# A graph kernel on one core: two of four source columns looked up on the engines, and 18 dense chunks finished later

## The diff under test

Two of the four source columns of each chunk are no longer gathered by GpSimd: their degrees are looked up by TensorE four chunks ahead, go through the rsqrt steps of VectorE with the destinations' and are copied into `d_all`. The one-hot rows of VectorE become sign codes: ScalarE computes Sign(row - i*128 - p + 0.5) over 768 columns instead of 512, and the table is stored as halved differences between neighbouring rows, so that the sum over sign codes telescopes to the wanted entry. The product takes 48 multiplications of a chunk instead of 32. The dense pass still makes x1 for all 49 chunks, but runs the two layers, the second norm and the store of the output for the first 31 only; the x1 rows of the last 18 go into a second table `x1m` too, and their layers run in a new pass between the sums and the messages. The wait of GpSimd for the output stores moves to just ahead of the output scatters.

```diff
+LS = 2
+LW = (TPC + LS) * P
+AHEAD = 4
+NOW = CH - 18
...
+                if n.late():
+                    dst_ap, parts = x_chunk(n.n, x1m)
+                    act.dma_start(dst_ap, x_in[0:parts, n.slot, :]).then_inc(d_st1m[n.slot], 16)
...
+                if c.n < CH:
+                    act.wait_ge(q_row[c.slot], rows_landed(c))
+                    if c.n + AHEAD >= 2:
+                        act.wait_ge(q_look, c.n + AHEAD - 1)
+                    else:
+                        for i in range(2):
+                            act.wait_ge(d_st[i], 16 * ((NOW - 1 - i) // 2 + 1))
+                    for i in range(LQ):
+                        ins = act.activation(l_hot[c.slot][:, i, looked(c)], l_row[:, c.slot, looked(c)], ACT.Sign,
+                                             bias=step_r[:, i:i + 1])
+                    ins.then_inc(q_hot, 1)
...
+            def dense_late(c):
+                g, o = c.back(2), c.back(4)
+                if o.late():
+                    act.wait_ge(d_out, o.n + 1)
+                    dst_ap, parts = x_chunk(o.n, out)
+                    act.dma_start(dst_ap, outb[0:parts, o.two, :]).then_inc(d_st[o.two], 16)
+                if c.late():
+                    act.wait_ge(d_zT, c.n - 1)
+                    act.wait_ge(d_c, 4 * (c.n - 1))
+                    for i in range(2):
+                        act.wait_ge(d_T, 2 * c.n + i + 1)
+                        act.activation(xT[:, c.two, i * 512:(i + 1) * 512], ps_xT[:, i, :], ACT.Copy).then_inc(d_Ts, 1)
+                    if c.n + 4 < CH:
+                        load_late(c.n + 4)
+                if g.late():
+                    act.wait_ge(d_z, g.n + 1)
+                    act.wait_ge(d_s2, g.n)
+                    act.activation(sq[:, 1, :], ps_z[g.two], ACT.Square).then_inc(d_sq2, 1)
+                if c.late():
+                    for q in range(4):
+                        i, half = divmod(q, 2)
+                        act.wait_ge(d_c, 4 * c.n + q + 1)
+                        if q == 0:
+                            act.wait_ge(d_o, c.n)
+                        act.activation(cT[0:HC, half * FREE + i * 512:half * FREE + (i + 1) * 512], ps[0:HC, 2 + half, :],
+                                       ACT.Gelu, bias=bc1[:, 0:1]).then_inc(d_cg, 1)
+                    act.wait_ge(d_o, c.n + 1)
+                    act.wait_ge(d_z, c.n - 1)
+                    act.activation(zT[:, c.two, :], ps_xT.rearrange("p a b -> p (a b)"), ACT.Gelu,
+                                   bias=bc2[:, 0:1]).then_inc(d_og, 1)
+
+            each_chunk(dense_late, 4, 4, NOW)
...
+            for a in range(2):
+                for g in range(LQ):
+                    pe.matmul(ps_step[a][:, g // 2, g % 2, :], step_d[:, :], parts[:, g, a, :], start=True, stop=False)
+                    mm = pe.matmul(ps_step[a][:, g // 2, g % 2, :], (step_n if g else step_p)[:, :], parts[:, (g - 1) % LQ, a, :],
+                                   start=False, stop=True)
+            mm.then_inc(q_step, 1)
+            pe.wait_ge(q_step, 3)
+
+            def look(b, tiles):
+
+                for t in tiles:
+                    for g in range(LQ):
+                        for a in range(2):
+                            mm = pe.matmul(ps_look[b.slot][t], l_hot[b.slot][:, g, t * P:(t + 1) * P], steps[:, g, a, :],
+                                           start=g == 0 and a == 0, stop=g == LQ - 1 and a == 1)
+                return mm
...
+                if -AHEAD <= b.n < CH:
+                    pe.wait_ge(q_hot, b.n + AHEAD + 1)
+                if b.real():
+                    if b.n + AHEAD >= 2:
+                        pe.wait_ge(q_sel, b.n + AHEAD - 1)
+                    mm = look(b, range(TPC))
+                    if not b.back(-AHEAD).real():
+                        mm.then_inc(q_look, 1)
                 if d.real():
                     pe.wait_ge(q_f, d.n + 1)
-                    if d.after(2):
-                        pe.wait_ge(q_v, 6 * (d.n - 1))
+                    if d.n >= 1:
+                        pe.wait_ge(q_v, 6 * (d.n - 1) + 5)
                     for t in range(TPC):
-                        mm = pe.transpose(ps_ag[d.slot][:, t * D:(t + 1) * D], fsum[:, d.slot, t * P:(t + 1) * P],
-                                          ident[0:D, 0:D])
-                    mm.then_inc(q_fT, 1)
-                if b.real():
-                    pe.wait_ge(q_hot, b.n + 1)
-                    if b.after(2):
-                        pe.wait_ge(q_sel, TPC * (b.n - 1))
-                    for t in range(TPC):
-                        for g in range(LQ):
-                            for a in range(2):
-                                mm = pe.matmul(ps_look[b.slot][t], l_hot[:, b.slot, g, t * P:(t + 1) * P], parts[:, g, a, :],
-                                               start=g == 0 and a == 0, stop=g == LQ - 1 and a == 1)
-                    mm.then_inc(q_look, 1)
-
-            each_chunk(sums_pass, 2, 3)
+                        mm_t = pe.transpose(ps_ag[:, t * D:(t + 1) * D], fsum[:, d.slot, t * P:(t + 1) * P], ident[0:D, 0:D])
+                    mm_t.then_inc(q_fT, 1)
+                if b.back(-AHEAD).real():
+                    if b.n + AHEAD >= 1:
+                        pe.wait_ge(q_sel, b.n + AHEAD)
+                    look(b, range(TPC, TPC + LS)).then_inc(q_look, 1)
...
+                if -AHEAD <= d.n < CH:
+                    dve.wait_ge(q_sel, d.n + AHEAD + 1)
+                if c.real():
+                    dve.wait_ge(q_pow, RS * (d.n + AHEAD))
+                    dve.wait_ge(g_d[c.n % 4], 16 * (TPC - LS) * (c.n // 4 + 1))
+                    dve.tensor_copy(d_all[:, c.n * TPC:c.n * TPC + LS], rstds[other][:, 2 * TPC:ew]).then_inc(q_put, 1)
                 root_step(1)
...
-                if m.real():
-                    dve.wait_ge(q_look, m.n + 1)
-                    for t in range(TPC):
-                        dve.scalar_tensor_tensor(l_sel[:, t, :], iota_cf[:, 0:LC], lcol[:, m.n * TPC + t:m.n * TPC + t + 1],
-                                                 ps_look[m.slot][t], ALU.is_equal, ALU.mult,
-                                                 accum_out=evars[other][:, TPC + t:TPC + t + 1]).then_inc(q_sel, 1)
+                if -AHEAD <= m.n < CH:
+                    dve.wait_ge(q_look, m.n + AHEAD + 1)
+                    for t in range(TPC + LS):
+                        n, at_col = (m.n, lcol) if t < TPC else (m.n + AHEAD, scol)
+                        if not 0 <= n < CH:
+                            continue
+                        tile = n * TPC + t % TPC
+                        ins = dve.scalar_tensor_tensor(l_sel[t], iota_cf[:, 0:LC], at_col[:, tile:tile + 1],
+                                                       ps_look[m.slot][t], ALU.is_equal, ALU.mult,
+                                                       accum_out=evars[other][:, TPC + t:TPC + t + 1])
+                    ins.then_inc(q_sel, 1)
...
-                    for i in range(LQ):
-                        ins = dve.tensor_scalar(l_hot[:, c.slot, i, :], l_row[:, c.slot, :], iota_r[:, i:i + 1],
-                                                None, ALU.is_equal)
-                    ins.then_inc(q_hot, 1)
...
+                b, g, h = c.back(1), c.back(2), c.back(3)
+                rstd, dv, tmp = drstd[:, 0, J:2 * J], dvar[:, J:2 * J], dnw[:, J:2 * J]
+
+                def root_steps(first, last):
+                    if h.late():
+                        for k in range(first, last + 1):
+                            rsqrt_step(k, rstd, dv, tmp, m_pow, RS * (h.n - NOW))
+
+                if h.late():
+                    dve.wait_ge(d_s2, h.n + 1)
+                    dve.tensor_scalar(dv, dsum[:, 2, :], 1.0 / D, EPS, ALU.mult, ALU.add).then_inc(m_v, 1)
+                    dve.wait_ge(m_v, h.n - NOW + 1)
+                    dve.wait_ge(d_out, h.n)
+                root_steps(1, 2)
+                if b.late():
+                    s = b.two
+                    dve.wait_ge(d_og, b.n + 1)
+                    dve.scalar_tensor_tensor(zT[:, s, :], xT[:, s, :], 2.0, zT[:, s, :], ALU.mult, ALU.add
+                                             ).then_inc(d_zT, 1)
+                root_steps(3, 5)
+                if g.late():
+                    dve.wait_ge(d_sq2, g.n + 1)
+                    dve.tensor_reduce(dsum[:, 2, :], col3(sq[:, 1, :]), AX.X, ALU.add).then_inc(d_s2, 1)
+                root_steps(6, RS)
+                if h.late():
+                    s = h.two
+                    dve.wait_ge(m_pow, RS * (h.n - NOW + 1))
+                    dve.wait_ge(d_st[s], 16 * h.uses)
+                    dve.tensor_tensor(col3(outb[:, s, :]), col3(ps_z[s]), wide(rstd, J, D), ALU.mult
+                                      ).then_inc(d_out, 1)
+
+            each_chunk(dense_late, 4, 3, NOW)
...
-                    pool.wait_ge(g_d[c % 4], 16 * TPC * (c // 4))
```

(183 more changed lines are left out.)

143 lines of the change are left out of this document (76 added, 67 removed).

## The computation

```python
deg = ones(N).at[src].add(1); dinv = rsqrt(deg)
y = segment_sum((dinv[src] * dinv[dst])[:, None] * x[src], dst, N) + (dinv * dinv)[:, None] * x
x1 = layernorm(x + y)
h = gelu(concat([x1[src], x1[dst], edge_attr]) @ W_m1 + b_m1)
boxes = segment_sum(gelu(h @ W_m2 + b_m2), dst, N)
c = gelu(concat([x1, boxes], 1) @ W_c1 + b_c1)
x2 = x1 + gelu(c @ W_c2 + b_c2)
out = layernorm(x1 + x2)
```

## The kernel as it stood

| what | value |
|---|---|
| median time | 1619.78 us |
| time of the profiled execution | 1622.44 us |
| its span | 1620.8 us |
| TensorE busy | 1008.6 us (62%) |
| VectorE busy | 1141.8 us (70%) |
| ScalarE busy | 698.0 us (43%) |
| GpSimd busy | 1209.5 us (75%), 1188 instructions |
| first and last piece of GpSimd's gathers of source x1 rows among the longest pieces of the chain | 1104.67 and 1341.39 us |
| first output scatter among them | 1356.55 us |
| mean granted TensorE clock | 0.848 of full speed |

### One profiled run, no edit

One profiled execution on the slowest core, in us unless ns is written; L12 is line 12 of the kernel. 1 busy time (PEld: TensorE's weight loads), 2 busy tenths in 40 slices (PEclk: granted clock), 3 DMA queues, 4 the chain that ended last, 5 costly groups with the idle time before them and its releaser, 6 DMA issues. The chain is left out here.

```text
span 1620.8 us, 23487 instructions
## 1 busy us (share of the span) xinstructions
PE 1008.6 (62%) x5753; PEld 600.2 (37%) x5753; DVE 1141.8 (70%) x3597; ACT 698.0 (43%) x1572; POOL 1209.5 (75%) x1188
## 2 busy tenths in 40 slices
PE   1992777777777775576666662004999999920000
PEld 0220344444444443466566662002555555510000
DVE  2998899999999996699999996002777777720000
ACT  1792666666666664033333333002666666610000
POOL 0787777777777777777777777777777777777775
PEclk9995899999999998778888896556999999965555
DMA  5102455555555652111111220012333333100000
GB/s 152 24 20 47 141 181 179 188 196 192 179 179 187 191 177 90 51 41 41 41 41 52 59 62 29 23 40 58 84 75 82 78 78 79 55 23 23 22 19 8
DMA packets 111479, 141.25 MB, mean 87 GB/s; under 512 B 60676, under 2 KB 71721, under 8 KB 111305
## 3 DMA queue, kind: packets, MB, share of 16 engines
q10 hardware_dynamic: 27527, 80.42, 14.5%
q0 software_dynamic: 37632, 29.82, 8.2%
q1 hardware_dynamic: 46230, 30.00, 7.3%
HBM read 77.90 MB, written 68.11 MB: 90 GB/s over the span
## 5 line engine op out<-in xcount | busy, mean ns | idle before, releaser
L1234 POOL DMA_INDIRECT x_all<-in_x_dram,idx x392 | 432.1, 1102 | 160.8 <-issue 119.2
L1254 POOL DMA_INDIRECT x1t<-x_all,idx x196 | 196.4, 1002 | 59.7 <-issue 59.1
L1279 POOL DMA_INDIRECT out_dram<-x_all,idx x196 | 195.7, 998 | 59.7 <-issue 58.8
L1244 POOL DMA_INDIRECT d_all<-dinv_t,idx x196 | 192.8, 984 | 59.8 <-issue 52.5
L1270 POOL DMA_INDIRECT x_all<-x1t,idx x196 | 190.2, 970 | 61.4 <-issue 53.2
L708 PE MATMUL ps<-xT,sq 128*128 128x196 bf16 x1568 | 185.5, 291 | 51.5 <-DVE xT L1105 47.0
L708 PEld LDWEIGHTS ps<-xT,sq 128*128 128x128 bf16 x1568 | 167.1, 115 | 64.4 <-issue 52.2
L666 PE MATMUL ps<-xT,wx_d 64*96 64x512 f32 x392 | 138.4, 641 | 38.4 <-ACT cT L508 38.4
L1146 DVE TENSOR_TENSOR_SCAN x_in<-x_in,ps 64x512 f32<-64x512 f32 x49 | 62.9, 1284 | 123.3 <-PE ps L753 120.7
L536 ACT ACTIVATE t_e<-vc_e 128x64 f32<-128x64 f32 x196 | 47.7, 244 | 235.4 <-DVE vc_e L1099 235.4
L508 ACT ACTIVATE cT<-ps,bc 96x512 f32<-96x512 f32 x196 | 123.0, 678 | 3.5 <-PE ps L666 3.4
(11 more groups left out here) (154 smaller groups left out, 2335.0 us busy)
## 6 DMA issues: line engine op xcount, KB each, us to landing
x_in<-in_x_dram ACTq DMA_DIRECT2D x48, 512.0 KB, 4.0
x1t<-x_in ACTq DMA_DIRECT2D x48, 512.0 KB, 4.7
out_dram<-outb ACTq DMA_DIRECT2D x48, 512.0 KB, 4.9
x_in<-next_t SPq DMA_DIRECT2D x49, 256.0 KB, 3.4
x_all<-in_x_dram,idx POOLq DMA_INDIRECT x392, 2.7
mask<-prev_t SPq DMA_DIRECT2D x49, 128.0 KB
cT<-look_t SPq DMA_DIRECT2D x49, 128.0 KB
d_all<-dinv_t,idx POOLq DMA_INDIRECT x196
```

What stands on the lines that cost most here:

```text
L1234: pool.indirect_dma_start(x_e[:, c, t, h, :], None, x, at(c, h * TPC + t)).then_inc(g_x[c % 4], 16)
L1244: pool.indirect_dma_start(d_all[:, column:column + 1], None, dinv_t, at(c, t)).then_inc(g_d[c % 4], 16)
L1254: pool.indirect_dma_start(x1t, at(c, 2 * TPC + t), x_e[:, c, t, 1, :], None, bounds_check=N - 1, oob_is_err=False).then_inc(q_sc[c % 4], 16)
L1279: pool.indirect_dma_start(out, at(k, 3 * TPC + t), x_e[:, k, t, 0, :], None, bounds_check=N - 1, oob_is_err=False).then_inc(r_sc[n % 4], 16)
```

## Measured

Run time went up by 6.5%.

The kernel took 1726.63 us in the median (1723.33 to 1728.56, four runs) against 1619.3 us before: a ratio of 1.0654, with a 95% interval of 1.0635 to 1.0673. It became 107 us slower. The profiled execution has a span of 1724.7 us.

The account below looks back on a forecast made before the run. GpSimd's transfer queue was taken as the bound, 126 us shorter and ending near 1495 us, with the sums, late chunks and messages path some 10 us away; some 15 us for lower clock gave 1512 us, 8 in 10 within 1488 to 1560.

Parts of the forecast that it names:

- The queue of GpSimd gets shorter by 126 us: GpSimd's indirect transfers: 98 of 196 `dinv` gathers go, at 1.29 us each; by this alone the kernel ends near 1495 us.
- The sums pass stays at 6.6 us a chunk and ends near 960 us: Sums pass: 6.6 us a chunk as before, from a start near 605 us, without holding up the output scatters.
- more work for TensorE (1.9 us): Sums pass: 16 more table products a chunk at some 0.118 us each, so 1.9 us more on TensorE.
- less for VectorE (one-hot rows gone): Sums pass: four one-hot instructions of 0.385 us move to ScalarE, while two more picks add 0.7 to 0.8 us.
- 605 us: Forecast start of the sums pass, after a dense pass shortened by 18 x 3.8 us.
- The late dense chunks at 10.6 us each, 195 us: After the sums: 18 late chunks at about 10.6 us run from 960 to 1155 us, under the gathers of sources.
- The messages' stage of 323 us cannot start before the late chunks are done: Messages after the late chunks: 1155 + 323 is 1478 us, then the last scatters and 10 us of tail.
- GpSimd stays the bound or nearly so, and 15 us are added for slower table products at a lower clock: End of kernel: the messages' path ends some 10 us from GpSimd's own; some 15 us are added for lower clock.
- The way in which it could end slower (9 us a chunk or more, 1635 us) and its chance: Sums pass: engines waiting in turn end it near 1095 us, messages near 1615; chance of a slower kernel 0.04.
- half a clock and late sign codes: Sums pass, slower case: TensorE's 48 products at half clock and the sign codes wait for each other, 9 us a chunk or more.

## Review

### Why the prediction was wrong

- **The main cause.** The kernel became 107 us slower because in the sums pass TensorE's transposes of the running sums were put behind the 32 table products of the destinations, while VectorE's scan needs these transposes to free one of only two buffers. With the single bank for the source columns this closed a ring through TensorE and VectorE: a chunk took 11.25 us, 6.74 us before. Two edits that leave every piece of the work in place show it. With the transposes moved back ahead of the products the kernel took 1520.1 us and 6.82 us a chunk; with their place kept and a third buffer given to the scan it took 1513.4 us and 6.38 us. Both are some 100 us faster than the kernel before. Both also keep the aggregate's one bank and the source products' one bank, so neither of these alone made the kernel slower; with only the source picks moved ahead, so that their bank comes free sooner, it took 1638.9 us and 9.35 us a chunk.
- **The queue of GpSimd gets shorter by 126 us.** Right in itself: 98 gathers and 129 us went. It was worth nothing in the change as made, because GpSimd then idled 277 us among the scatters of corrected rows, where the sums did not deliver.
- **The sums pass stays at 6.6 us a chunk and ends near 960 us.** This is the step that failed. It set more work for TensorE (1.9 us) and less for VectorE (one-hot rows gone) against each other and kept the period "as before". By the work of the engines the answer was sound: with the transposes moved back or a third buffer the same work took 6.38 to 6.82 us a chunk. But the diff also moved the transposes behind the products, cut the aggregate's banks from two to one and gave the source products one bank, and the prediction followed none of these waits around. The sums ended near 1171 us, 211 us later than forecast, and 47 x (11.25 - 6.6) = 219 us is what the longer period makes of it. The late chunks then took 7 us more than forecast and the rest of the kernel 5 us less: 1512 + 211 + 7 - 5 is 1725 us, and 1726.6 was measured. So this one term carries the miss. The end near 960 us does not follow from the forecast's own figures, as 605 us and 49 chunks of 6.6 us make 928 us, and nothing in it names the other 32 us. It was near all the same: with the transposes moved back the late chunks began at 967.6 us, with the third buffer at 949.9 us.
- **The late dense chunks at 10.6 us each, 195 us.** 18 of them make 191 us, and the forecast names no row for the 10.6 us. Measured were 202 us, near enough. They save time rather than cost it while the ring stands: with all 49 dense chunks back in the dense pass the kernel took 1758.8 us in one run, 32 us more.
- **The messages' stage of 323 us cannot start before the late chunks are done.** Right: it started at 1373 us, right behind them, and TensorE's last product of it ended near 1698 us, 325 us later; with the last scatters it was 352 us to the end of the program.
- **GpSimd stays the bound or nearly so, and 15 us are added for slower table products at a lower clock.** In the change as made GpSimd idled 277 us in the sums, but behind them it ran without a gap of its own, 524 us from its last scatter of a corrected row to its last output scatter, next to the late chunks and messages on TensorE: these two paths did end nearly together. With the third buffer GpSimd had 26 scatters left when the last output rows were ready, and the kernel took 1513.4 us against the 1512 us forecast, but that closeness is partly luck. The granted clock was 1.00 from 700 to 900 us, so the 15 us did not go where the forecast put them. GpSimd's own order came out longer instead: its first scatter of a corrected row started 124 us earlier than before the change (724.5 and 848.9 us), its last output scatter only 108 us earlier (1502.3 and 1610.7 us), because the gathers of sources and the output scatters took longer. Why they were is not shown.
- **The way in which it could end slower (9 us a chunk or more, 1635 us) and its chance.** It named the place and the form, engines that wait for each other in turn, but not the links, and its size was short by 2.25 us a chunk. It blamed half a clock and late sign codes. From 720 to 1150 us no wait of TensorE for the sign codes is listed; ScalarE makes them in 3.4 us a chunk beside the rest. The clock did fall, to 0.79 from 0.84, but as a consequence: with the scan's wait taken away it is 1.00 with the same 48 products a chunk. A slower kernel had been given a chance of 0.04, and the diff had the lines in it from which the ring could be counted: 2.7 + 1.1 + 3.0 + 0.5 us on TensorE and about 4 us on VectorE, in series.

### What to carry to other kernels

When a change reorders the instructions of an in-order engine or takes a buffer away, adding up the work of each engine is not enough: follow the waits once around from a result back to itself, add the lengths, and compare this sum with the busiest engine's work. Two engines that are each idle for about 40% of a stage and name each other as releasers in the waits, as many times, are the sign of such a ring; it is opened by one more buffer or by putting the short instruction that frees a buffer ahead of the long ones. Before a shorter queue is counted as time saved, check that what feeds it keeps its pace.

### What the runs showed that I had not expected

- The ring paid twice. Its 3.0 us of destination products account for most of the 4.43 us between 11.25 and 6.82 us; the 16 source products that stay in the ring took 2.66 us with the clock at 0.79 and 1.54 us at 1.00, which is 1.1 us more. So the wait also cost clock, and the longer products stood in the ring again.
- The kernel with more TensorE work ran at a higher clock than the kernel before it: 1.00 against 0.84 in the same stretch, with 48 products a chunk against 32.
- Sign codes cost ScalarE 3.42 us a chunk for 4 x 768 columns and did not hold the sums up: with the third buffer ScalarE was busy for 168 of 200 us and VectorE for 194.
